# Four dummy bf16 products in place of two ahead of the second scores in each slot of the first attention, and four in its drain

## The chip, the cores and the metric

The kernel runs on one core of one Trainium2 chip. The metric is the device time of one execution in microseconds, the median of several runs.

## The reference

Two transformer layers run over x of shape 8 x 128 x 128 (8 batches of 128 tokens, width 128). Each layer adds a cross attention with 16 heads over a context of 77 rows per batch, and then a mixture-of-experts feed-forward: in layer 0 16 experts of which each token takes 4, in layer 1 8 experts of which it takes one. The stage that the change touches is the attention of layer 0:

```python
q = (x @ q_w + q_b).reshape(B, N, H, hd).transpose(0, 2, 1, 3)
kv = (cond @ kv_w + kv_b).reshape(B, condN, 2, H, hd)
attn = jnp.einsum('bhnd,bhmd->bhnm', q * scale, k)
attn = jax.nn.softmax(attn, axis=-1)
out = jnp.einsum('bhnm,bhmd->bhnd', attn, v)
return out @ proj_w + proj_b
...
logits = xn @ wg + bg
vals, idx = jax.lax.top_k(logits, K)
```

x is layer-normalised ahead of each part, and each part's result is added to x.

## The kernel before, in words

Every engine has a program written out by hand. The order on TensorE (PE) is that of the calls in its block, and it is kept in step with the other engines by two counters for each PSUM bank: `filled`, which PE raises when a product is complete, and `freed`, which the reader raises. `plan_banks` at the top numbers the uses of each bank. The change alters none of that.

The first attention (`attention_0` in the block of PE) works in 8 slots, one for each batch i, and a drain. A slot does for batch i:

- `scores_0(i, 0)` (L1631): the scores of half of the heads, into banks S0 and S1. VectorE (DVE) takes their maxima into NM (L1187) and frees the banks.
- from slot 3 on `rank(0, i - 3)` (L1765, L1766): where the tokens of batch i - 3 go in their experts' lists. DVE makes the destination rows slot_u of it (L1297, L1301), and GpSimd (POOL) sends the rows of that batch to the buffer `dispatched` in HBM with four indirect DMAs (L760).
- from slot 1 on `keep_clock(bank["O"], SLOT_WARM)` (L1577): the dummy products. They multiply a 128 x 128 by a 128 x 512 part of a bf16 tile `warm` of zeros into bank O, and nobody reads the result. They wait until bank O is free of the batch before the last.
- `scores_0(i, 1)` (L1631): the other half of the heads, into the same banks, so it waits for DVE's first maxima.
- `pv_0(i - 1)` (L1670) and `sums_0(i - 1)` (L1676): values times probabilities and the softmax sums of the batch before, into bank O, in the order of 16 and 16 instructions; in slot 1 a second call of `keep_clock` stands ahead of them. `xnT(0, i - 2)` (L1749) stands between the two.
- `shiftT(i)` (L1637), `logits(0, i - 2)` (L1756), `keysT(i)` (L1645) and `bias(i)` (L1655): the transposed scores with the maxima taken off. ScalarE (ACT) makes the exponentials (L854).
- `proj(0, i - 1)` (L1736): the output projection, from which DVE, POOL and ACT make the input of the router (XR, mv, rstd, XN).

The drain behind slot 7 works off the last batches. It begins with `k1(0, 2)` (L1780), two of the 16 key products of the second layer, and one call of `keep_clock`; the other key products and four value products (L1963) fill the waits up to the expert loop, whose own row of ten dummy products (`LOOP_WARM`) stands at its start.

One fp32 product is recorded in the trace as two MATMULs and two LDWEIGHTS, a bf16 product as one of each. Of the 18 dummy products that the slots and the drain execute, 10 have a record of the MATMUL. The places are these:

```python
if 0 <= i - 1:
    use("O", J("O", "u", 0, i - 1, 0))
    keep_clock(bank["O"], SLOT_WARM)
scores_0(i, 1)
...
if i == 1:
    keep_clock(bank["O"], SLOT_WARM)
pv_0(i - 1)
...
k1(0, 2)
use("O", J("O", "u", 0, B - 1, 0))
keep_clock(bank["O"], SLOT_WARM)
pv_0(B - 1)
```

Of the kernel before, what the change touches and what calls it, by code (L numbers as in the profile page):

```python
# [43 lines left out]
EPS = 1e-5  # L44

WARM = (12, 2, 2)
SLOT_WARM = 2

LOOP_WARM = (10, 6)
LIMIT = 7.0  # L50
# [298 lines left out]
def build(nc, x, ctxT, cst, ind, q_w, kv_w, proj_w, proj_b, norm_s, wg, bg, wp0, b2_0,  # L349
# [9 lines left out]
    with ExitStack() as ctx:  # L359
# [203 lines left out]
        def J(b, *what):  # L563
            return job[(b, *what)]
# [1002 lines left out]
        def _(pe):  # L1567
            def use(bk, n):

                if n > 1:  # L1570
                    pe.wait_ge(freed[bk], n - 1)
                return bank[bk]

            def keep_clock(o, n=1):

                for _ in range(n):
                    nc.tensor.matmul(o[:], warm[:, 0:128], warm[:], start=True, stop=True)  # L1577
# [45 lines left out]
            def scores_0(b, m):  # L1623
                if b % 4 == 0 and m == 0:
                    qk = ("S3", "S2")[b // 4]
                    pe.wait_ge(freed[qk], J(qk, "q0", b // 4))
                    pe.wait_ge(freed[f"T{b // 4}"], J(f"T{b // 4}", "k0", b // 4))
                use("S0", J("S0", "scores", 0, b, m))
                for g in (2 * m, 2 * m + 1):
                    r = slice(32 * g, 32 * g + 32)  # L1630
                    ins = nc.tensor.matmul(bank[f"S{g % 2}"][:, 0:GM], QT0[r, T * b:T * b + T],  # L1631
                                           KX0[r, :, M * b:M * b + M], start=True, stop=True)
                ins.then_inc(filled["S0"], 1)
# [26 lines left out]
            def pv_0(b, heads=range(GH)):  # L1660
                if 0 in heads:
                    use("O", J("O", "u", 0, b, 0))
                    if b % 4 == 0:
                        vk = ("O", "M")[b // 4]
                        pe.wait_ge(freed[vk], J(vk, "v0", b // 4))
                    for g in range(NG):
                        pe.wait_ge(freed[KEYS_T[g]], J(KEYS_T[g], "keysT", b, g))
                for j in heads:
                    for g in range(NG):
                        nc.tensor.matmul(bank["O"][32 * g:32 * g + 32, 0:128], V0[:, b, GH * g + j, :],  # L1670
                                         PT0[b % 2][:, g, 128 * j:128 * j + 128], start=(j == 0), stop=(j == GH - 1))
# [112 lines left out]
            def attention_0():  # L1784
                for i in range(B):
# [6 lines left out]
# [4 lines that stand above are left out]
# [7 lines left out]
                    else:  # L1803
# [4 lines that stand above are left out]
# [14 lines left out]
# [3 lines that stand above are left out]
# [275 lines left out]
```

## Time and profile before

| | us |
|---|---|
| median of 3 runs | 365.17 |
| lowest and highest | 363.59, 368.5 |
| the profiled execution's own time | 365.17 |
| its span in the profile | 363.1 |
| mean granted clock of TensorE, share of full | 0.869 |
| PE busy | 313.3 (86%) |
| DVE, ACT, POOL busy | 189.5, 177.8, 134.9 |

The span runs from the first to the last recorded instruction; 2.07 us of the execution's own time lie around it. The profile calls the engines PE (TensorE's matmuls), PEld (its weight loads), DVE, ACT, POOL and SP. An idle time "<-issue" is one in which the engine waited for nothing that the profile shows, and "<-remote" one whose releaser it can't name. PEclk is the granted clock of TensorE: 1.00 is 2.4 GHz and 0.50 is 1.2 GHz. A row of busy times by window gives the window, its length, then busy time and instructions of PE, PEld, DVE, ACT and POOL, and last the granted clock, the DMA share and the GB/s. The eight slots and the drain lie between 13.5 and 135.2 us of the span.

### The profile page before, as it was taken

To read this page: it belongs to the slowest core of one execution; us is meant where nothing else is said; L and a number is where in the kernel's file an instruction comes from. 1 tells how busy PE (TensorE), PEld (TensorE's weight loads), DVE (VectorE), ACT (ScalarE), POOL (GpSimd) and SP (SyncE) were. 2 spreads that over 40 slices of the span, in tenths; PEclk is the share of its full clock that TensorE was granted. 3 is DMA by queue.
4 is the path that set the end of the run, shared out by engine and by line. 5 is a ranking of instruction groups with operands and counts; after the bars stand their busy time and mean duration, and the time that the engine had idled before them with its cause. 6 is when DMAs were issued, how large, how long until landed. Compare 5 with 4: busy or idle time off the path is not lost.

```text
span 363.1 us, 7861 instructions
## 1 busy us (share of the span) xinstructions
PE 313.3 (86%) x2613; PEld 232.7 (64%) x2623; DVE 189.5 (52%) x634; ACT 177.8 (49%) x615; POOL 134.9 (37%) x191
## 2 busy tenths in 40 slices
PE   7799799899889999999998879699998988579880
PEld 3476557657657447989875535567777767459880
DVE  4537335236323245667765474547777764317670
ACT  0735123112033435776656473777788783026450
POOL 6222552352443700000004536365446444524541
PEclk9999887656665559999999898899999999599996
DMA  8999910000183144677731121332212220068612
GB/s 196 314 285 288 304 42 9 31 29 3 31 281 106 51 121 136 186 219 230 193 119 52 29 87 30 96 94 83 82 35 88 76 76 8 28 181 257 194 37 72
DMA packets 43543, 43.34 MB, mean 119 GB/s; under 512 B 6496, under 2 KB 39504, under 8 KB 43488
## 3 DMA queue, kind: packets, MB, share of 16 engines
q1 hardware_dynamic: 35488, 32.21, 30.8%
q0 software_dynamic: 3040, 5.74, 5.3%
q10 hardware_dynamic: 4976, 4.90, 4.1%
q8 instruction: 21, 0.34, 0.4%
q14 instruction: 18, 0.15, 0.1%
HBM read 26.29 MB, written 17.07 MB: 119 GB/s over the span
## 4 chain that ended last, share of the span: by engine, by line
PE 58%; issue 9%; ACT 8%; DVE 8%; SPq 7%; DMA 5%; POOL 3%; POOLq 0%; ACTq 0%; DVEq 0%
ACT scratch L902 5%; PE bank_S L1991 4%; PE bank_S L1780 4%; PE bank_O L1676 4%; PE bank_S L1631 3%; PE bank_S L1705 3%; PE bank_S L1645 3%; PE bank_O L1670 3%; PE bank_M L1742 2%; PE bank_S L1693 2%; PE bank_S L1655 2%; PE bank_T L1713 2%; SPq L659 2%; PE bank_T L1645 2%; DMA qw_sb<-q_w_dram 2%
## 5 line engine op out<-in xcount | busy, mean ns | idle before, releaser
L760 POOL DMA_INDIRECT dispatched<-XN,slot_u x40 | 40.7, 1019 | 22.4 <-DVE slot_u L1301 14.0
L902 ACT ACTIVATE scratch<-bank_S,negmax 128x77 f32<-128x77 f32 x128 | 39.5, 341 | 6.4 <-DVE negmax L1198 6.4
L768 POOL DMA_INDIRECT G<-expert_out,yslot x32 | 33.1, 1035 | 18.4 <-DMA expert_out<-OS 10.1
L854 ACT ACTIVATE QT<-bank_T 128x256 f32<-128x256 f32 (+2 forms) x47 | 16.4, 351 | 27.8 <-PE bank_T L2012 9.1
L902 ACT ACTIVATION_READ_ACCUMULATOR scratch<-bank_S,negmax 128x1 f32 x128 | 28.5, 223 | 0.0
L854 ACT ACTIVATE PT<-bank_T 77x512 f32<-77x512 f32 x40 | 21.9, 596 | 9.9 <-PE bank_T L1713 9.6
L1705 PE MATMUL bank_S<-W,XT 128*128 128x308 f32 x64 | 23.2, 493 | 3.5 <-ACT XT L854 3.5
L798 POOL TENSOR_TENSOR late<-late,C 128x1 f32<-128x1 f32 x15 | 3.0, 197 | 55.2 <-DMA late<-wp_dram 55.2
L1226 DVE RECIPROCAL RS<-bank_O 128x128 f32<-128x128 f32 x8 | 7.7, 957 | 29.1 <-remote 15.9
L838 POOL DMA_INDIRECT result<-OS,token x15 | 14.4, 957 | 20.5 <-DVE OS L1549 18.1
L738 POOL TENSOR_SCALAR var_eps<-mv 128x1 f32<-128x1 f32 x8 | 2.0, 245 | 46.4 <-DVE mv L1142 46.4
L1705 PEld LDWEIGHTS bank_S<-W,XT 128*128 128x128 f32 x64 | 12.7, 217 | 9.5 <-ACT XT L854 4.0
L1713 PE MATMUL bank_T<-C,scratch 128*77 128x128 f32 x128 | 17.7, 284 | 0.5 <-DVE scratch L1209 0.5
L1198 DVE TENSOR_REDUCE negmax<-bank_S 128x8 f32<-128x616 f32 x16 | 12.8, 797 | 9.4 <-PE bank_S L1705 9.3
L1713 PEld LDWEIGHTS bank_T<-C,scratch 128*77 128x77 f32 x128 | 15.5, 154 | 3.2 <-issue 1.9
L1187 DVE TENSOR_REDUCE NM<-bank_S 128x8 f32<-128x616 f32 x16 | 12.7, 795 | 8.9 <-PE bank_S L1631 8.9
L1991 PE MATMUL bank_S<-QT,W 128*128 128x256 f32 x64 | 16.6, 382 | 0.0
L1780 PE MATMUL bank_S<-ctx_sb,Wk_sb 96*128 96x308 f32 x24 | 15.2, 756 | 0.9 <-issue 0.3
L1645 PE MATMUL bank_S<-W 32*77 32x128 f32 x128 | 14.6, 363 | 1.5 <-issue 1.4
L1991 PE MATMUL bank_S<-QT,late 128*128 128x256 f32 x60 | 15.6, 382 | 0.0
L719 POOL TENSOR_SCALAR var_eps<-mv 128x1 f32<-128x1 f32 (+1 forms) x10 | 2.3, 229 | 34.9 <-DVE mv L1142 34.9
L1631 PE MATMUL bank_S<-W 32*128 32x308 f32 x64 | 13.9, 512 | 1.6 <-DVE W L1174 0.8
(275 smaller groups left out, 829.9 us busy)
## 6 DMA issues: line engine op xcount, KB each, us to landing
dispatched<-zeros SPq DMA_DIRECT2D x8, 1024.0 KB, 9.5
W<-wp_dram SPq DMA_DIRECT2D x8, 578.0 KB, 3.5
late<-wp_dram SPq DMA_DIRECT2D x7, 578.0 KB, 4.9
QT<-dispatched SPq DMA_DIRECT2D x31, 128.0 KB, 2.3
expert_out<-OS ACTq DMA_DIRECT2D x31, 128.0 KB, 2.4
late<-wp_dram SPq DMA_DIRECT2D x15, 193.0 KB, 2.5
W<-wp_dram SPq DMA_DIRECT2D x2, 772.0 KB
W<-wp_dram SPq DMA_DIRECT2D x2, 579.0 KB, 7.2
```

Of the source, the lines that this page charges most:

```text
L760: nc.gpsimd.indirect_dma_start(out=xs_dram, out_offset=bass.IndirectOffsetOnAxis(ap=slot_u[:, b, k:k + 1], axis=0), in_=XN[:, b, :], in_of ...
L768: nc.gpsimd.indirect_dma_start(out=G[:, b % 2, k, :], out_offset=None, in_=ys_dram, in_offset=bass.IndirectOffsetOnAxis(ap=yslot[:, b, k:k ...
L838: nc.gpsimd.indirect_dma_start(out=result, out_offset=bass.IndirectOffsetOnAxis(ap=token[:, u:u + 1], axis=0), in_=rows_out[:, u % 8, :], ...
L854: nc.scalar.activation(dst, src, func, **kw).then_inc(freed[bk], 1)
L902: ins = nc.scalar.activation(P[:, b % 2, g, M * j:M * j + M], bank[f"S{g}"][:, M * j:M * j + M], ACT.Exp, bias=negmax[:, g, j:j + 1], accu ...
L1631: ins = nc.tensor.matmul(bank[f"S{g % 2}"][:, 0:GM], QT0[r, T * b:T * b + T], KX0[r, :, M * b:M * b + M], start=True, stop=True)
L1645: nc.tensor.matmul(bank[KEYS_T[g]][0:M, 128 * j:128 * j + 128], KX0[r, j, M * b:M * b + M], QT0[r, T * b:T * b + T], start=(j == 0), stop= ...
L1676: ins = nc.tensor.matmul(bank["O"][32 * g:32 * g + 32, 128:256], C[0:M, C_SUM + 32 * j:C_SUM + 32 * j + 32], PT0[b % 2][:, g, 128 * j:128 ...
L1705: nc.tensor.matmul(o[:, 0:GM], XT1[:], A1[:, b, GH * g:GH * g + GH, :], start=True, stop=True)\
L1713: ins = nc.tensor.transpose(o[0:M, 128 * j:128 * j + 128], P[:, b % 2, g, M * j:M * j + M], ident)
L1780: nc.tensor.matmul(o[:, 0:308], Wk_sb[:, 128 * c:128 * c + 128], ctx_sb[:, 308 * half:308 * half + 308], start=True, stop=True)\
L1991: nc.tensor.matmul(o[:, 0:256], weights_of(u)[:, 128 * half:128 * half + 128], xeT[:, r:r + 2, :], start=True, stop=True).then_inc(filled[ ...
```

## The change

One constant is changed: each of the nine calls of `keep_clock` that take `SLOT_WARM` (one in each of the slots 1 to 7, a second one in slot 1, and one in the drain) issues four dummy products in place of two. That is 18 bf16 products more. Nothing else changes: the other engines' programs are the same row for row.

```diff
 WARM = (12, 2, 2)
-SLOT_WARM = 2
+SLOT_WARM = 4
 
 LOOP_WARM = (10, 6)
```

On PE, in slot 1 of the first attention (L1577 is a dummy product, L1631 a product of the second scores, L1670 and L1676 are values and sums), the order before and now:

```order
-L1577 MATMUL bank_O<-warm 128x512 x2
-L1631 MATMUL bank_S<-W 128x308 x2
-L1577 MATMUL bank_O<-warm 128x512 x2
+L1577 MATMUL bank_O<-warm 128x512 x4
+L1631 MATMUL bank_S<-W 128x308 x2
+L1577 MATMUL bank_O<-warm 128x512 x4
 L1670 MATMUL bank_O<-PT,W 32x128 x16
 L1676 MATMUL bank_O<-PT,C 32x128 x16
```

Nothing changed its place; both rows of dummies in this slot are twice as long.

On PE, in slot 3, and alike in slots 4 to 7 (L1765 and L1766 are the rank products):

```order
 L1765 MATMUL bank_M<-mask,C 128x16
 L1766 MATMUL bank_M<-C 128x16
-L1577 MATMUL bank_O<-warm 128x512 x2
+L1577 MATMUL bank_O<-warm 128x512 x4
 L1631 MATMUL bank_S<-W 128x308 x2
```

The rank products, from which the indirect DMAs follow, stay ahead of the dummies; the second scores and all that is behind them come after two more products.

On PE, at the start of the drain (L1780 is a key product of the second layer):

```order
 L1736 MATMUL bank_M<-pw_sb,OT 128x128
 L1780 MATMUL bank_S<-ctx_sb,Wk_sb 128x308 x2
-L1577 MATMUL bank_O<-warm 128x512 x2
+L1577 MATMUL bank_O<-warm 128x512 x4
 L1670 MATMUL bank_O<-scratch,W 32x128 x16
 L1676 MATMUL bank_O<-scratch,C 32x128 x8
```

The values and sums of the last batch stand two products later; the key products behind them keep their places.

## Rows read from the trace of the kernel before

**Rows 1.** The page: span, busy times, granted clock in 40 slices of 9.1 us.

```profile
span 363.1 us, 7861 instructions
PE 313.3 (86%) x2613; PEld 232.7 (64%) x2623; DVE 189.5 (52%) x634; ACT 177.8 (49%) x615; POOL 134.9 (37%) x191
...
PEclk9999887656665559999999898899999999599996
```

**Rows 2.** Busy times by window: slots 2, 3, 5, 6, 7 and the drain.

```profile
27.10:34.50 7.40, 6.88 (x145) 4.88 (x145) 4.90 (x16) 2.92 (x8) 1.30 (x3) 1.00 1.03 288
34.50:46.90 12.40, 10.36 (x150) 7.53 (x150) 5.46 (x19) 3.23 (x9) 5.41 (x7) 0.86 0.93 277
...
59.80:72.50 12.70, 11.22 (x149) 7.94 (x150) 5.41 (x18) 2.94 (x9) 5.09 (x7) 0.77 0.08 23
72.50:86.90 14.40, 14.03 (x150) 9.55 (x150) 5.46 (x18) 2.60 (x8) 5.08 (x7) 0.50 0.06 19
86.90:100.90 14.00, 12.23 (x153) 9.01 (x154) 5.90 (x20) 2.79 (x7) 6.04 (x8) 0.74 0.08 25
100.90:135.20 34.30, 32.66 (x132) 18.32 (x133) 12.54 (x52) 12.74 (x30) 14.32 (x23) 0.55 0.43 141
```

**Rows 3.** The same view, stretches at half clock and one behind the drain's dummies.

```profile
42.90:46.40 3.50, 3.40 (x60) 3.28 (x59) 2.48 (x10) 0.28 (x2) 0.00 (x0) 0.53 0.88 300
...
66.70:87.10 20.40, 19.33 (x216) 14.14 (x218) 8.05 (x29) 4.08 (x10) 5.57 (x8) 0.50 0.06 18
...
104.70:107.70 3.00, 2.26 (x49) 1.33 (x38) 0.00 (x0) 0.00 (x0) 1.92 (x2) 0.99 1.06 386
107.80:134.70 26.90, 26.33 (x61) 14.85 (x61) 10.99 (x45) 9.98 (x23) 10.04 (x17) 0.50 0.32 100
```

**Rows 4.** POOL in order of time, slot 3: start, length, what, [idle before].

```profile
37.18 1.23 POOL L760 DMA_INDIRECT dispatched<-XN,slot_u  x1 [0.20 <-issue]
...
41.25 0.96 POOL L760 DMA_INDIRECT dispatched<-XN,slot_u  x1 [0.30 <-issue]
```

**Rows 5.** The chain that ended last, slot 3: start, length, what.

```profile
36.99 1.01 PE bank_O L1670 x32
...
39.04 0.22 issue
39.27 0.45 PE bank_O L1676 x6
...
42.01 0.99 issue
```

**Rows 6.** DVE in order of time, slot 3, behind the sums.

```profile
43.22 0.96 DVE L1226 RECIPROCAL RS<-bank_O 128x128 f32<-128x128 f32 x1 [5.38 <-remote]
```

**Rows 7.** PE in order of time, slot 2, around the dummies.

```profile
27.08 0.79 PE L1631 MATMUL bank_S<-W 32*128 32x308 f32 x4
28.03 0.38 PE L1577 MATMUL bank_O<-warm 128*128 128x512 bf16 x1 [0.16 <-issue]
28.77 0.79 PE L1631 MATMUL bank_S<-W 32*128 32x308 f32 x4 [0.36 <-DVE NM L1187]
```

**Rows 8.** The chain that ended last: dummies in slots 4 and 6 and in the drain.

```profile
47.98 0.22 PE bank_M L1766 x2
48.27 0.38 PE bank_O L1577
...
74.83 0.22 issue
75.04 0.63 PE bank_O L1577
...
103.00 0.22 issue
103.22 0.64 PE bank_O L1577
```

**Rows 9.** SP's DMA queue in order of time: the loop's first rows.

```profile
127.05 1.76 SPq L659 DMA_DIRECT2D QT<-dispatched  x4
```

## The prediction

> **What bounds the kernel now.** I read the page first, then the busy times by window, the chain that ended last, and each engine in order of time in the stretch that the change touches.
>
> The page shows PE busy for 86% of the span, and DVE, ACT and POOL for at most 52%. In the slices the granted clock falls from 9 to between 5 and 8 tenths from the fifth slice to the fifteenth, which is the first attention and its drain [rows 1]. So PE sets the pace there, and its clock is what one could hope to win.
>
> The windows give the slots. Slot 2 takes 7.4 us at full clock. Slot 3 takes 12.4, slot 5 12.7, slot 6 14.4 (all of it at 1.2 GHz) and slot 7 14.0 us; the drain takes 34.3 us at a mean of 0.55 [rows 2]. Two things set slots 3 to 7 apart from slot 2. One is small: the rank products. The other is large and stands in POOL's order of time: from slot 3 on POOL sends four indirect DMAs in each slot, in slot 3 from 37.18 to 42.21 us [rows 4]. Some 1.9 us after the first of them PE, in the middle of the sums, begins to pause for 0.22 to 0.33 us between groups of six short records, and once for 0.99 us [rows 5]. None of these pauses names a releaser. DVE, which waits for the sums, shows 5.38 us of idle time with a remote releaser, and starts at 43.22 us [rows 6]. So the signals between the engines are late too. The pauses recur behind the indirect DMAs of the other slots. The clock drops to 1.2 GHz in or just after these pauses (in slot 3 at 42.9 us), stays there while keysT and bias run without a pause (PE busy 3.40 of 3.50 us at 0.53), and comes back only after them [rows 3]. In slots 6 and 7 it stays low for 20.4 us with PE busy 19.33 of them, and in the drain for 26.9 us with PE busy 26.33 [rows 3].
>
> In short: the pauses bring the clock down, and being busy does not surely bring it back. The dummies stand ahead of the second scores, 1.2 us and more before the first pause. Two more of them don't fill a pause.
>
> **The change part by part.** It adds 18 bf16 products: two at each of nine places. Nothing is removed or moved, no wait is added, and no DMA is issued by what moves on PE.
>
> *The price of one.* In slot 4, at full clock, the rank products end at 48.20 (47.98 + 0.22), and the two dummies end at 48.65 (48.27 + 0.38): 0.45 us for two. In slot 6, at half clock, the two run from 74.83 to 75.67 (0.22 + 0.63, one record being missing): 0.85 us. In the drain they run from 103.00 to 103.86: 0.86 us [rows 8]. So two more cost 0.45 us at 2.4 GHz and 0.85 us at 1.2 GHz where PE waits for nothing.
>
> *Slots 1 and 2, the place ahead of the second scores.* PE waits here for the maxima. In slot 2 the first scores end at 27.87 (27.08 + 0.79), two dummies end at 28.41, and PE then idles 0.36 us for DVE's NM and starts at 28.77 [rows 7]. Four dummies take 0.90 us and end at 28.77. Cost 0 to 0.1 us, and slot 1 is built alike. I take 0.05 us for both.
>
> *Slot 1, the second call.* No wait follows it. Cost 0.45 us.
>
> *Slots 3, 4, 5 and 7, at full clock when the dummies come.* The rank products have already covered the wait for the maxima, so the extra 0.45 us stands bare ahead of the second scores. But POOL's indirect DMAs hang on the projection and the rank, both ahead of the dummies on PE, and so keep their time. In slot 3 the first starts at 37.18, 0.19 us after L1670 has started [rows 4, 5]. With PE 0.45 us later it is still in the second scores then. These are long records, four in 0.72 us or so, against 32 in 1.01 us for L1670; so PE is only a few instructions behind when the slow stretch begins. In it the supply of instructions sets the pace and no longer the time of each: six records in 0.45 us and then 0.33 us of nothing [rows 5]. So a part of the delay is given back as shorter pauses. Bounds: 0 (all given back) and 0.45 us (none; DVE and ACT also late). The row nearest to it is that of the short records: 0.45 us of them would be some 14, and the long ones that stand there instead are two or three. That argues for the lower half: 0.25 us each, 1.0 us for four.
>
> *Slot 6, at half clock throughout.* It has hardly a pause to hide in. 0.85 us.
>
> *The drain.* Its dummies run at half clock: 0.86 us. Pauses follow in the sums. Bounds 0.3 and 0.86; I take 0.6 us.
>
> The sum: 0.05 + 0.45 + 1.0 + 0.85 + 0.6 = 2.95 us. With nothing given back it is 0.1 + 0.45 + 1.8 + 0.85 + 0.86 = 4.1 us, with everything that can be 0.45 + 0.85 + 0.3 = 1.6 us.
>
> Does it reach the end? Behind the drain comes the expert loop, which needs its first rows. SP issues them at 127.05 us over 1.76 us [rows 9], while PE comes to the loop at 135.2: some 6 us of slack, so PE sets when the loop starts and a delay of PE passes on. The profiled execution took 365.17 us, its span 363.1 and 2.07 around it, and it is also the median of the three runs. So the sum gives 365.17 + 2.95 = 368.1 us.
>
> *What the clock does.* The extra products come ahead of the pauses, so the falls stay. Whether it comes back earlier the trace of before can't say, so I bound it. From above nothing: slots 3, 4 and 6 are followed by full clock now, and a shift of 0.1 to 0.5 us in each slot may lose one of these returns. From below: a slot of 14.4 us becomes one of 12.7, and the drain's 26.9 us at half clock shorten until the loop's rows bind, 6 us at most [rows 2, 3, 9]. I take zero, the value between.
>
> The Trainium skill ("TensorE: Matmul & The Clock Gate", Part 1) says that "the default state is throttled, and activity releases the throttle". By that rule a longer dense row would be the right means, and the sum would turn negative (the first rival). The trace agrees in part only: in 20.4 us PE was busy 95% of the time and the clock was 0.50 [rows 3].
>
> **The rivals.**
>
> *A. The longer rows bring the clock back (faster).* For it: the clock was back at 104.7 us, soon after the drain's dummies, and bf16 products of 512 columns are the densest work here. At half clock a row of four takes 1.7 us. Against it: the dummies of slot 6 at 74.83 were followed by twelve more microseconds at 0.50 [rows 3, 8]. Partial form: slot 6 and 7 gain 1.7 us each, the drain half of its 6: 6.4, less 2.95, is -3.5 us, 361.7 us. Full form (no half clock anywhere): keysT and bias take 1.75 us in place of 3.5, so a slot with pauses is 10.7 us; against 12.4, 12.7, 14.4 and 14.0, and 12.5 for slot 4 by its neighbours, that is 12.5 us, with the drain 18.5, less 2.1 for the products at full clock (0.05 + 0.45 + 5 x 0.25 + 0.3): -16.4 us, 348.8 us.
>
> *B. The later PE loses a return of the clock (slower).* The place is proj at the end of slots 3, 4 and 6, where the clock now rises. If the shift makes it miss in two of them, the slots behind run wholly at half clock as slot 6 did: 1.7 us each [rows 2], and their dummies cost 0.85 in place of 0.25, so 2.3 us each. 4.1 + 4.6 = 8.7 us, 373.9 us. It decides from the second lost return on; one alone gives 370.5. For it: slots 5 and 7 miss it already with much the same work.
>
> *C. All is hidden.* The pauses and the waits take up the whole of it but slot 6: about +0.9 us, 366.0 us. Against it: L1631 follows the dummies in slot 4 without idle time.
>
> *D. The change doesn't do what it says.* The order shows four in place of two at each place; excluded.
>
> **How the numbers follow.** My forecast (2 to 4 us lost, clock as before) 0.45; A partial 0.20; A full 0.06; B 0.17; C 0.12. The median of three varied from 363.59 to 368.5, so each case is blurred by some 2 us. Changes of under 2% (7.3 us) are about what a measurement of this kernel can't tell from none. Faster by over 2% (below 357.9): A full, and a quarter of A partial, 0.11. Slower by over 2% (above 372.5): half of B and a small part of the forecast, 0.13. Within: 0.76. The likeliest case alone has 366 to 371. The range goes from 360 (A partial with its spread; A full and the rest of A left out) to 374 (B): 360 to 374 leaves out about 0.2.
>
> **What would show each step.** In the profile after: slot 2 within 0.1 us of 7.4; in slots 3, 4, 5 and 7 the gap from the rank products to the second scores 0.9 us in place of 0.45, and the pauses in the sums shorter by part of that; slot 6's dummies 1.7 us if it is at half clock; the indirect DMAs as long behind the projection as now; the clock falling behind each group of indirect DMAs; the loop starting at about 138 us in place of 135.2, and nothing changed behind it. I am wrong if the mean granted clock of the slots rises clearly (A), if whole slots more are at 0.50 (B), or if a slot's length does not grow although its dummies did (C).

## The result, and the profile after

The first comparison took twelve runs of each kernel. Before had a median of 364.92 us, the changed kernel one of 365.11 us, with runs from 356.22 to 367.79. The ratio that goes with it is 0.979 (95% interval 0.971 to 0.987), although the medians agree. Both kernels scatter by 12 to 15 us from run to run, and the longer runs are those with the lower mean clock (0.929 at 356.2 us, 0.865 at 367.7). The ratio compares only the fast end of that scatter, where the changed kernel had two runs of twelve, at 356.2 and 357.3 us.

So the changed kernel was timed twice more (e9 and e13 below), with ratios of 1.013 (1.006 to 1.019) and 0.999 (0.993 to 1.004). Over all runs it has a median of 364.8 us (31 runs, mean 364.0), and before one of 363.3 us (110 runs, mean 363.3). The means differ by 0.7 us with a standard error of 0.7 us; the 2.95 us that were forecast lie outside that. Four dummies in place of two made no difference that these runs can show.

The page of the changed kernel. Its profiled execution took 365.53 us; the lines answer to [rows 1].

```profile
span 363.6 us, 7897 instructions
PE 313.5 (86%) x2631; PEld 232.6 (64%) x2641; DVE 189.5 (52%) x634; ACT 177.0 (49%) x615; POOL 135.3 (37%) x191
...
PEclk9899855855859998999996898899999999799996
```

The span is 0.5 us longer. In the slots the clock is somewhat lower than before, but it is back from the thirteenth slice on, where before had 5 tenths until the fifteenth. The windows show what lies behind it. First slot 4 of the kernel before, which [rows 2] leave out:

```profile
46.90:59.80 12.90, 11.65 (x150) 8.18 (x150) 5.35 (x18) 3.56 (x10) 5.24 (x7) 0.74 0.08 22
```

Then slots 2 to 7, the drain, and the start of the expert loop of the changed kernel:

```profile
28.80:36.20 7.40, 7.24 (x148) 5.08 (x148) 4.94 (x16) 2.93 (x8) 1.29 (x3) 1.00 1.03 285
36.20:48.80 12.60, 11.37 (x152) 7.88 (x152) 5.40 (x19) 3.48 (x9) 5.41 (x7) 0.78 0.79 240
48.80:63.30 14.50, 14.28 (x152) 9.70 (x152) 5.46 (x18) 2.83 (x8) 5.08 (x7) 0.50 0.07 21
63.30:76.20 12.90, 11.51 (x152) 7.99 (x152) 5.46 (x18) 3.00 (x8) 5.09 (x7) 0.76 0.07 22
76.20:90.70 14.50, 14.28 (x152) 9.71 (x152) 5.45 (x18) 2.96 (x8) 5.08 (x7) 0.50 0.06 19
90.70:105.00 14.30, 12.02 (x155) 8.66 (x156) 5.90 (x20) 2.70 (x7) 6.04 (x8) 0.74 0.08 25
105.00:129.20 24.20, 21.86 (x134) 11.99 (x136) 8.89 (x44) 12.12 (x29) 14.12 (x22) 0.94 0.49 162
129.20:143.00 13.80, 9.32 (x43) 7.01 (x43) 7.09 (x18) 5.06 (x14) 0.76 (x4) 0.88 0.50 145
```

Against [rows 2]: slot 2 is as long as before. Slot 7 ends at 105.0 in place of 100.9 us, so PE comes to the drain 4.1 us late; 1.7 us of that lie ahead of slot 2 (28.8 against 27.1), of which slot 1's second row of dummies is 0.45; the traces of kernels with two or four dummies there start slot 2 anywhere from 27.1 to 29.6. Two slots are wholly at 1.2 GHz and no longer one, but so they are in e1 below, with two dummies in the slots. The drain is 10 us shorter, because the clock is back in it. PE reaches the loop at 129.2, 6.0 us earlier than before (135.2). Then the lead is lost: in the loop's window PE is busy for 9.32 of 13.80 us.

PE in order of time in the changed kernel, at the start of the loop (start, length, [idle before]):

```profile
132.32 0.41 PE L1977 MATMUL bank_T<-C,QT 128*128 128x128 f32 x2 [0.56 <-DMA QT<-dispatched]
...
138.57 0.48 PE L1977 MATMUL bank_T<-C,QT 128*128 128x128 f32 x2 [3.90 <-DMA QT<-dispatched]
```

SP's queue in the same stretch; before's first gathers (the transfers that fetch the loop's rows) are [rows 9]:

```profile
128.64 1.77 SPq L659 DMA_DIRECT2D QT<-dispatched  x4
131.48 3.71 SPq L642 DMA_DIRECT2D late<-wp_dram  x4
135.99 11.86 SPq L659 DMA_DIRECT2D QT<-dispatched  x9
```

SP starts the gathers when the last of POOL's indirect DMAs is done (in this trace it ends at 127.35 us, before's at 125.77, each 1.3 us ahead of the first gather). The fifth gather stands behind four loads of extra experts' weights, which take SP 3.71 us. PE, six microseconds early, waits 3.90 us for it, and a stretch at a lower clock follows. The products of L1991 behind the loop's second result in bank O (L2000) ran at 145.46 us before and at 145.24 now. Of the 6.0 us of lead 0.2 are left.

This floor is not a fixed time, since it moves with the slots. From the end of slot 7 to the product of the fifth gather it is 33.6 us here, and 33.7, 33.4, 33.2, 33.5 and 33.7 in e1, e2, e13, e7 and e14. So a delay in the slots goes through to the loop, but of a drain that is 10 us shorter only 4 to 5 us do: from the end of slot 7 to the loop's second result in bank O it is 39.4 us here and 43.7 before.

In slot 3 the changed kernel shows the price and its return. The chain that ended last:

```profile
37.55 0.81 PE bank_O L1577 x3
38.36 0.72 PE bank_S L1631 x4
...
40.35 1.02 PE bank_O L1676 x28
41.38 0.31 issue
41.69 0.43 PE bank_O L1676 x4
...
43.94 0.70 issue
```

The dummies take 0.88 us (from 37.48, where the rank products end, to 38.36) in place of 0.45. The sums now get 28 records done ahead of the first pause in place of 21 in the same chain of before, and pause once in place of three times; the long pause, which stands in keysT, is 0.70 us in place of 0.99 [rows 5]. The slot is 0.2 us longer, not 0.45, although its clock is lower than before's (0.78 against 0.86).

### The profile page after: what moved, and what is told of

Read it like the earlier page. It is cut to its first block, busy times and chain, and to the rows that moved or that the text cites. A ratio compares the mean times of both kernels' runs of the same rounds, so it can differ in the third digit from the quotient of the medians.

```text
span 363.6 us, 7897 instructions
## 1 busy us (share of the span) xinstructions
PE 313.5 (86%) x2631; PEld 232.6 (64%) x2641; DVE 189.5 (52%) x634; ACT 177.0 (49%) x615; POOL 135.3 (37%) x191
## 4 chain that ended last, share of the span: by engine, by line
PE 61%; issue 11%; ACT 9%; DVE 6%; DMA 5%; SPq 3%; POOL 2%; another core or an unknown queue 0%; POOLq 0%; ACTq 0%; DVEq 0%
PE bank_S L1991 6%; ACT scratch L902 6%; PE bank_S L1631 4%; PE bank_O L1676 3%; PE bank_S L1645 3%; PE bank_S L2022 3%; PE bank_S L1705 3%; PE bank_O L1670 3%; PE bank_O L1577 3%; PE bank_S L1693 3%; PE bank_S L1655 2%; PE bank_T L1713 2%; PE bank_M L1742 2%; PE bank_O L2000 2%; DMA QT<-dispatched 2%
## 5 line engine op out<-in xcount | busy, mean ns | idle before, releaser
L1991 PE MATMUL bank_S<-QT,W 128*128 128x256 f32 x64 | 17.7, 401 | 0.0
L1977 PE MATMUL bank_T<-C,QT 128*128 128x128 f32 x62 | 12.2, 281 | 4.6 <-DMA QT<-dispatched 4.6
L1631 PE MATMUL bank_S<-W 32*128 32x308 f32 x64 | 15.3, 558 | 0.8 <-DVE W L1174 0.8
L1991 PE MATMUL bank_S<-QT,late 128*128 128x256 f32 x60 | 15.6, 383 | 0.0
L854 ACT ACTIVATE XNT<-bank_M 128x128 f32<-128x128 f32 x8 | 2.2, 277 | 26.7 <-PE bank_M L1749 18.2
```

What stands on the lines that cost most here:

```text
L854: nc.scalar.activation(dst, src, func, **kw).then_inc(freed[bk], 1)
L1977: ins = nc.tensor.transpose(o[:, 128 * u:128 * u + 128], xin[:, 2 * (p % RING) + u, :], ident)
L1991: nc.tensor.matmul(o[:, 0:256], weights_of(u)[:, 128 * half:128 * half + 128], xeT[:, r:r + 2, :], start=True, stop=True).then_inc(filled[ ...
```

## The experiments

Dummies in slots 1 to 7 / in the drain. The columns up to the drain are from one trace of each kernel, times in us; the last two are from runs, all 110 for before and those of its own comparison for each other row.

| kernel | slots 3 to 7 | of these wholly at 0.50 | drain | runs | median |
|---|---|---|---|---|---|
| before, 2 / 2 | 66.4 | 1 | 34.3 | 110 | 363.3 |
| e1, 2 / 4 | 66.7 | 2 | 23.9 | 12 | 364.1 |
| e2, 4 / 2 | 68.0 | 2 | 23.8 | 12 | 364.2 |
| changed, 4 / 4 | 68.8 | 2 | 24.2 | 12 | 365.1 |
| e9, changed | 68.2 | 2 | 33.5 | 7 | 365.4 |
| e13, changed | 67.4 | 2 | 23.9 | 12 | 363.0 |
| e3, 0 / 0 | 64.2 | 1 | 30.0 | 12 | 364.4 |
| e4, 8 / 8 | 59.0 | 0 | 24.0 | 12 | 358.3 |
| e6, 16 / 16 | 62.6 | 0 | 24.9 | 12 | 365.0 |

A trace holds scatter from elsewhere, too: from the loop's second result in bank O to the end, where none of these kernels differ, it is 218.5 us before, 219.2 in the changed kernel, 214.9 in e13 and 213.6 in e4. The times of the traces can't be compared as wholes, only the stretches in the table.

**e1 and e2: one part of the change at a time.**

```diff
 k1(0, 2)
 use("O", J("O", "u", 0, B - 1, 0))
-keep_clock(bank["O"], SLOT_WARM)
+keep_clock(bank["O"], DRAIN_WARM)
```

with 2 and 4 in e1, 4 and 2 in e2.

> Four dummies in the drain alone, two in the slots. Theory 1 (the drain's longer row brings the clock back and the key products then keep it): the drain, 34.3 us in the trace of before and 24.2 us in that of after, is near 24 us in this profile with a mean clock above 0.9, and the median falls by 1 to 4 us. Theory 2 (the drain's clock is a matter of where the clock's changes happen to fall, in any kernel): the drain is as often at half clock as before, and the median is within 1 us of before or 0.5 us above it.

> Four dummies in the slots alone, two in the drain. Theory 1: slots cost 2 to 3 us more in sum and the drain runs near half clock, as in the trace of before: median 1 to 3 us above before. Theory 2: the drain's clock is as in after, and the times scatter from 356 to 368 us as those of after do.

Ratios 0.995 (0.987 to 1.004) and 0.997 (0.991 to 1.002). The drains of e1 (first) and of e2 (second):

```profile
101.20:125.10 23.90, 21.84 (x136) 11.82 (x135) 8.86 (x44) 11.97 (x29) 14.12 (x22) 0.93 0.49 164
```

```profile
104.10:127.90 23.80, 21.79 (x134) 11.69 (x134) 8.81 (x43) 11.93 (x29) 14.11 (x22) 0.93 0.49 164
```

The drain is at full clock with four dummies and with two. That fits theory 2: the short drain of the changed kernel's trace is not owed to its own two extra products. e9 later showed the converse, a drain of 33.5 us at 0.60 with four. Over twelve runs each, the mean clock is 0.870 with four in the drain alone and 0.882 with four in the slots alone, against 0.869 before (standard error about 0.005 for each of the two). So what the change does to the clock comes more likely from the slots' dummies.

**e3, e4 and e6: none, eight and sixteen.**

```diff
-SLOT_WARM = 2
+SLOT_WARM = 0
```

(8 in e4, 16 in e6; the drain with them.)

> No dummies in the slots and the drain. If dummies only cost time, this is 3 to 4 us faster than before (nine rows of 0.45 to 0.85 us, less 0.9 us where DVE is waited for). If they hold or bring back the clock, the mean clock of the slots falls below that of before (0.5 to 0.8) and the median is 3 us or more above before.

> Eight dummies in place of two at all nine places. If the rows only cost: nine places with six more products each, 1.35 us at full clock and 2.55 us at half, 11 to 15 us slower. If a longer row surely brings the clock back: no slot is wholly at 0.50, the drain is at full clock, and the loss is under 6 us.

> Sixteen dummies at all nine places. Eight gave a median 5 to 6 us below before at a mean clock of about 0.92. If the gain comes from the clock alone it has little left to give above 0.92, while eight more products at nine places cost 1.8 us each at full clock: 8 to 14 us above the eight, a median of 366 to 372. If the rows are hidden by the pauses, within 3 us of the eight.

Ratios 0.995 (0.989 to 1.000), 0.988 (0.977 to 0.998) and 1.008 (1.002 to 1.014). The mean clock over the runs rises with the number: 0.836 for none, 0.869 for two, 0.880 for four, 0.923 for eight, 0.937 for sixteen. The time does not follow it: up to four the products cost what the clock gives back, at eight they are ahead, at sixteen they have lost it again. Eight beat even the more hopeful of its two expectations, which still had a loss; sixteen came out a little below the range of its first one. None against before is the plainest reading: without 18 products, at a clock 0.03 lower, the median is within 1.1 us of before's. I had expected either 3 us less or 3 us more.

Slots 3 to 6 with eight:

```profile
37.90:48.60 10.70, 9.76 (x155) 6.33 (x154) 4.91 (x17) 3.10 (x8) 5.41 (x7) 1.00 0.75 222
48.60:61.40 12.80, 11.49 (x158) 7.73 (x156) 5.79 (x21) 3.27 (x9) 5.24 (x7) 0.87 0.08 24
61.40:72.00 10.60, 9.62 (x155) 6.17 (x155) 4.85 (x16) 2.67 (x7) 5.24 (x7) 1.00 0.09 26
72.00:83.00 11.00, 10.08 (x155) 6.42 (x155) 5.25 (x19) 3.11 (x8) 5.24 (x7) 1.00 0.09 25
```

A slot with six more products than before's slot 3 [rows 2] is 1.7 us shorter. It is at 2.4 GHz throughout, so keysT and bias don't take double. The pauses are not gone. The chain that ended last still has them in the sums:

```profile
42.95 0.84 PE bank_O L1676 x22
43.80 0.28 issue
...
44.51 0.30 issue
...
45.24 0.30 issue
```

POOL's first indirect DMA starts at 40.58 us, so the first pause comes 3.2 us behind it and not 1.9, and the pause of 0.99 us is missing. With eight dummies ahead of them the same kind of pauses no longer goes with a fall of the clock in this slot.

**e5: the indirect DMAs moved away.**

```diff
-            for i in range(2, B):
-                route_rstd(0, i - 2)
-                if 0 <= i - 3:
-                    scatter(0, i - 3)
...
+            for b in range(B):
+                route_rstd(0, b)
+            for b in range(B):
+                scatter(0, b)
```

> Two dummies as before, but POOL sends all 32 indirect DMAs of the first layer behind slot 7. If the indirect DMAs make PE's pauses and the pauses bring the clock down: slots 3 to 7 have no issue pauses over 0.15 us in the sums, stay at a clock of 1.00 and last 7.8 to 8.5 us each in place of 12.4 to 14.4; the whole is slower, since 32 times 1.27 us of POOL stand ahead of the expert loop. Rival (PE's own instruction supply): the pauses stay and the slots keep 12 to 14 us.

One run: 360.1 us. Slots 3 and 6 by window:

```profile
35.50:42.90 7.40, 7.40 (x149) 5.31 (x149) 5.33 (x19) 2.97 (x8) 1.30 (x3) 1.00 1.02 292
57.80:65.20 7.40, 7.40 (x151) 5.32 (x150) 5.33 (x19) 2.97 (x8) 1.30 (x3) 1.00 0.01 2
```

Not one pause, full clock, with two dummies, and 7.4 us in place of 12.4 to 14.4. So the pauses come with POOL's indirect DMAs, and with two dummies in the slot the falls of the clock come with them as well. The slots end at 73.7 us in place of 100.9. Most of that is given back at the loop, where PE waits 29.3 us for POOL's 32 transfers:

```profile
126.25 0.69 PE L1971 MATMUL bank_T<-C,QT 128*128 128x128 f32 x2 [29.30 <-DMA QT<-dispatched]
```

**e10, e11 and e12: no pauses in slots 3 to 6, with two, none and four dummies.**

```diff
-            scatter(0, B - 3, range(1))
+            scatter(0, 0)
             route_rstd(0, B - 2)
-            scatter(0, B - 3, range(1, 4))
+            scatter(0, 1)
             route_rstd(0, B - 1)
...
+            for b in range(2, B):
+                scatter(0, b)
```

(no scatter in the loop ahead of it).

> Two dummies; POOL sends the first four indirect DMAs in slot 7 and the others behind it, beside the drain's key products. With all of them later the slots lasted 7.4 us each and the expert loop waited 29 us for POOL. If pauses belong to whatever short products run beside the indirect DMAs: slots 3 to 6 stay at 7.4 us, slot 7 and the first sums of the drain have pauses, the key products have hardly any, the last indirect DMA ends near 109 us in place of 123, and the time is 342 to 350 us.

> As e10 with no dummies in slots and drain. If dummies serve only to answer pauses: slots 3 to 6 stay at full clock without them and are 0.2 to 0.45 us shorter each, and since the loop then waits for POOL the time is within 2 us of e10. If the slots need them for the clock: stretches at 0.50 appear in slots 2 to 6 and they last 9 us and more.

> As e10 with four dummies. With no pauses and the clock at full, four can only cost: slots 1 and 2 as with two or 0.5 us longer, slots 3 to 7 0.45 us longer each, the whole 0 to 3 us above e10.

Medians 358.8, 373.6 and 361.1 us; ratios 0.994 (0.990 to 0.999), 1.020 (1.006 to 1.034) and 1.002 (0.996 to 1.007). One of the quiet slots of each, with two:

```profile
42.20:49.60 7.40, 7.40 (x149) 5.34 (x148) 5.33 (x19) 2.97 (x8) 1.30 (x3) 1.00 0.42 138
```

with none:

```profile
53.20:63.80 10.60, 10.15 (x147) 7.86 (x146) 5.39 (x18) 2.79 (x8) 1.14 (x3) 0.68 0.01 3
```

and with four:

```profile
43.00:50.90 7.90, 7.90 (x153) 5.57 (x152) 5.39 (x19) 3.04 (x8) 1.30 (x3) 1.00 0.32 101
```

This is the bare price of the change: 7.4 to 7.9 us, where two extra products were read as 0.45 us. Here the clock has nothing to give back (its mean over the runs is 0.894 with two and 0.890 with four), and the price reaches the end: e12's mean is 2.2 us above e10's (standard error 0.7). It is also what the dummies are there for: without them the quiet slot falls to 1.2 GHz in part and takes 10.6 us, although PE has no pause in it, only 0.45 us of waiting for the maxima. Two are enough, four add only their price. In e11 that holds for slots 4 to 6, while slots 2 and 3 stayed at 1.00 for 7.5 us each. e11 came out as its second case had it, and e12 as expected; e10's time missed its expectation (358.8, not 342 to 350). With POOL's transfers beside it the drain took 34.4 us at a clock of 0.60, and the last transfer ended at 121 us, not 109:

```profile
76.90:111.30 34.40, 31.78 (x133) 17.18 (x133) 10.12 (x46) 11.64 (x28) 22.89 (x27) 0.60 0.40 131
```

**e7 and e14: eight where the pauses are, two in slots 1 and 2.**

```diff
-                        keep_clock(bank["O"], SLOT_WARM)
+                        keep_clock(bank["O"], SLOT_WARM if i > 2 else 2)
```

with `SLOT_WARM = 8`, and 2 in slot 1's second call.

> Eight dummies in slots 3 to 7 and in the drain, two at the three places of slots 1 and 2, where no pauses are. Theory (the gain belongs to the slots with indirect DMAs): the clock of slots 3 to 7 is as with eight everywhere, and 12 to 18 products less at 0.22 us save 2 to 4 us of it: 354 to 357. If the early rows matter, too: 358 or more.

> Eight dummies in slots 3 to 7 and the drain, two in slots 1 and 2, a second time, since the first had six runs only: 354 to 358 if that result holds, a ratio of 0.975 to 0.985 to before.

Medians 355.3 and 354.3 us (six runs each), ratios 0.980 (0.974 to 0.987) and 0.981 (0.974 to 0.988). Both as expected, and the lowest medians of the study, 3 to 4 us below e4 with 18 products fewer. By the means it is 2.1 us with a standard error of 1.2, so the step from e4 is likely and not shown. No slot is wholly at 0.50 in either trace.

**e8: the fifth gather ahead of three of the extra weights.**

```diff
-                    for m in range(AHEAD):
-                        load_extra(m)
+                    load_extra(0)
...
+                if 4 <= p < 3 + AHEAD:
+                    load_extra(p - 3)
```

> As e7, and SP issues one extra expert's weights ahead of the loop's fifth gather in place of four, the other three one at a time behind the next gathers. With four in a row PE waited 4.6 us for that gather when it came to the loop early (eight everywhere). If that wait gives back a part of the drain's gain: 2 to 4 us below e7. If the extra weights then come late: no gain, with PE waiting for w_in instead.

PE's wait for the fifth gather fell from 3.92 us in e7 to 0.45 us, and one of 1.57 us for the seventh came in its place. The loop's second result in bank O came 12.1 us after the drain's end in place of 15.1. But the median was 357.0 us (six runs from 348.6 to 362.7), ratio 0.973 (0.964 to 0.983). So the wait is the weights' order; whether the time gains by moving them stays open.

**e9 and e13: the changed kernel again.**

> The changed kernel itself once more, for more runs and a second trace. If four in place of two make no difference, the median is within 2 us of before's of this call and lies between those of none (364.4) and eight (358.3); if the first job's ratio of 0.979 was real, it is 6 us or more below.

> The changed kernel a third time. Over the 19 runs so far its median is 365.2 us, with two runs below 359 and the rest from 361 up, and the ratios of its two jobs stand on both sides of one (0.979 and 1.013). If it is no faster than before: median 363 to 367, at most one run in six below 359. If the first job's 0.979 was real: a median of 360 or less.

Medians 365.4 (7 runs) and 363.0 us (12 runs), ratios 1.013 and 0.999. No run of e9 and two of e13 are below 359. e9 lies 2.5 us above before's median of the same comparison, just outside the 2 us of its expectation; the first ratio did not recur.

**e15: the transfers two slots later, with eight beside them.**

```diff
-                if 0 <= i - 3:
-                    scatter(0, i - 3)
+                if 0 <= i - 5:
+                    scatter(0, i - 5)
```

with two dummies up to slot 4, eight from slot 5 on, and four batches behind slot 7.

> As e14, and the indirect DMAs of a batch go out two slots later, so that slots 3 and 4 have none, with two dummies there. Slots 3 and 4 then last 7.4 us at full clock in place of 10.7 to 12.8, and POOL has two batches (10 us) more in the drain. If PE's slots set the time: 4 to 7 us below e14. If POOL's chain then sets the start of the expert loop: within 2 us of e14, with PE waiting there for its first rows.

Median 357.4 us, ratio 0.989 (0.985 to 0.994): slots 3 and 4 took 7.4 and 7.5 us as expected, but the drain took 33.5 us, and PE waited 3.52 us in the loop. By the medians it is 2 to 3 us slower than e7 and e14, where I had expected 4 to 7 us less, or the same within 2. Slot 7 took 16.3 us at 0.56 and the drain was at 0.62, so in this trace what the moved transfers gained in the slots was lost again behind them.

## Why the prediction was wrong

*What bounds the kernel, and the pauses.* Right as to where the pauses come from, and shown: e5 took the indirect DMAs away and with them every pause and every fall in slots 3 to 7. The prediction had only read it from their order in time. "The pauses bring the clock down" is half of it. In e4 pauses came and the clock stayed at 1.00 (slot 3); in e11 no pause came and it fell (0.68). The number of dummies decides along with the pauses, and this the forecast left out.

*The price of a product.* Right: 7.4 to 7.9 us between e10 and e12 is 0.5 us, read off as 0.45. Slot 2 kept its 7.4 us, and slot 1's second row took what it was said to.

*Slots 3 to 7 at 0.25 and 0.85 us.* Right in kind. Slots 3 to 7 sum to 66.4 and 66.7 us with two (before, e1) and to 68.8, 68.0, 68.2 and 67.4 us with four; the means differ by 1.6 us, and 1.85 were forecast. The 0.85 us for slot 6 depends on the trace. A slot at half clock without a pause goes from 13.7 (e1) to 14.5 us (e2), which is the full price. Before's slot 6 was 14.4 us already, since its sums took 2.65 us where its values, as many records, took 1.87; in the changed kernel's trace they take 1.86, and the slot is 14.5 us. The two slots of e1 (first) and e2 (second):

```profile
59.30:73.00 13.70, 13.62 (x151) 9.45 (x150) 5.45 (x18) 2.63 (x8) 5.08 (x7) 0.50 0.07 22
```

```profile
48.50:63.00 14.50, 14.50 (x151) 9.69 (x150) 5.45 (x18) 2.86 (x8) 5.08 (x7) 0.50 0.07 21
```

*The drain, 0.6 us.* Not to be seen in single traces, which differ by 10 us there. e1, which has only this part, is 0.8 us above before by the median and 0.4 below by the mean (363.0).

*"I take zero" for the clock: the step that failed.* The term for the clock was put at zero as the middle between two bounds; it should have been a gain of some 1.5 to 2.3 us. 2.95 us were forecast, and the runs give 0.7 us by the mean and 1.5 by the median. The mean clock over the runs rose from 0.869 to 0.880 (standard error of the difference 0.004). Among before's 98 runs with a clock on record, a run is 1.5 us shorter for each 0.01 of its mean clock; by that the rise is worth 1.7 us, an estimate that brings 2.95 down to 1.3 us. Where the clock did not move, between e10 and e12, the price showed at the end: 2.2 us (standard error 0.7). It was an ordered effect of the number of products, which none, eight and sixteen show on both sides of it. In which slots or runs the clock comes back the single traces don't show: the slots of all four traces with four dummies are longer than those with two, and whether the drain is short more often stays open. The first comparison, with its ratio below one, had the sign against the forecast as well; the later two don't bear it out.

*Rival A* was the right mechanism at the wrong dose. With eight the slots stay at 2.4 GHz or return to it at once. With four, two of five slots were wholly at half clock in each of four traces. The sentence of the Trainium skill that activity releases the throttle ("TensorE: Matmul & The Clock Gate", Part 1) is borne out by the order of the mean clocks from 0.836 with none to 0.937 with sixteen. In a single slot it is not: the one of e2 above was busy for 14.50 of 14.50 us and stayed at 0.50.

*The end of the path.* "A delay of PE passes on" held for a delay in the slots, but a shorter drain passes on less than half: POOL's last indirect DMA and SP's order behind it give a floor a few microseconds below. The prediction had put that slack at 6 us from the first gathers and did not look at the fifth. *Rival B* was not needed: one more slot at half clock is there (two against one in before's trace), but e1 has two as well. (Its 370.5 us for one lost return starts from the sum of 2.95 us, its 373.9 for two from that of 4.1; from 4.1 one gives 371.6.) *Rival C* has the number nearest to the measured one, 0.9 us, and not the mechanism: the waits and pauses do not take up the products, since the slots grew by 1.6 us. That the two agree is chance.

Open stays what in an indirect DMA slows PE's instruction supply and the signals of all engines; no run here separates the two. Why the drain is at one clock in one run and at the other in the next stays open, too.

## What to carry to other kernels

Dummy products are priced at their bare length only where the clock doesn't depend on them: in front of a stretch that another engine disturbs, a long enough row held the clock through it (eight here), and a smaller one paid nearly its whole price for little. Look first for what makes the pauses: moving it (e5) was worth 27 us in the slots, though most came back in the next stage. Where the clock makes a kernel scatter by 3%, one trace is no base for a sum under 1%, and a ratio from two runs of twelve isn't a result.

## What the runs showed of the hardware

Four indirect DMAs in a row on POOL slow PE, whose sums and keysT use none of their data: pauses of 0.22 to 0.33 us between groups of about six short records, starting 1.9 us after the first transfer. DVE, which reads the sums, starts 2.2 us behind their end before (43.22 against 41.06) and 2.7 us in the changed kernel (44.83 against 42.12); in e5, without these DMAs, it starts 0.1 us behind it (40.31 against 40.24). Moving the DMAs away made a slot of 12.4 us one of 7.4.

Bf16 products of zeros, 0.22 us each, kept up the clock: with two in a slot it was 1.00 and the slot 7.4 us long, with none 0.68 and 10.6 us (e10 against e11). The fall in e11 came with a single wait of 0.45 us in the slot.
